# VectorE's work of a step in another order: where the statistics, the dots and the last normalisation stand between the low parts of G

## The edit

`dots` can be done in parts. In a step VectorE's order becomes: `statistics1` follows the low part of chunk 2 instead of preceding it; one graph's dots come before `aggregate1`, and the other three follow the low part of chunk 3; `statistics2` moves behind the low part of chunk 4, `aggregate2` and `centre2` behind that of chunk 5, `finish2` behind that of chunk 6. The waits move along. No operation is added or removed, and the other engines' programs stay as they are.

```diff
--- before.py
+++ after.py
@@ -540,13 +540,13 @@
         def _(dve):
             dve.wait_ge(s_id, 5)
 
-            def dots(m, g, l):
+            def dots(m, g, l, qs=range(GPI)):
 
                 if l:
                     dve.wait_ge(x_done, GPI * (m - ITEMS + 1))
                 if l == 2:
                     dve.wait_ge(s_rows2, 16 * 6)
-                for q in range(GPI):
+                for q in qs:
                     if l == 0:
                         dve.wait_ge(x0_done, GPI * m + q + 1)
                     for a in range(2):
@@ -755,9 +755,7 @@
                 n, nxt, far, last, prev = at(l, i, 0), at(l, i, 1), at(l, i, 2), at(l, i, 3), at(l, i, -1)
                 feat, new = input_group(l, i, 3), input_group(l, i, 4)
                 for c in range(KH):
-                    if c == 2 and nxt is not None:
-                        dve.wait_ge(bn1, GPI * (nxt + 1))
-                    if c == 3 and prev is not None:
+                    if c == 5 and prev is not None:
                         dve.wait_ge(bn2, GPI * (prev + 1))
                     if c == 5 and new is not None:
                         dve.wait_ge(in_bn, GPI * (new + 1))
@@ -778,27 +776,30 @@
                             residual2(prev, 1 - p)
                         if nxt is not None:
                             residual(nxt, group(l, i, 1), 1 - p)
+                    if c == 2:
+                        if nxt is not None:
                             statistics1(nxt, 1 - p)
-                    if c == 2:
+                            dve.wait_ge(bn1, GPI * (nxt + 1))
+                        if last is not None:
+                            dots(last, group(l, i, 3), layer(l, i, 3), range(1))
                         if nxt is not None:
                             aggregate1(nxt)
                         if last_of_layer(l, i):
                             w1_lo(l + 1, 0, 2)
+                    if c == 3:
                         if first_of_layer(l, i):
                             w2_lo(l, 4, 5)
                         if last is not None:
-                            dots(last, group(l, i, 3), layer(l, i, 3))
+                            dots(last, group(l, i, 3), layer(l, i, 3), range(1, GPI))
+                    if c == 4:
                         if prev is not None:
                             statistics2(prev, 1 - p)
-                    if c == 3 and prev is not None:
-                        aggregate2(prev)
-                        centre2(prev, group(l, i, -1), 1 - p, layer(l, i, -1))
-                    if c == 4:
-                        if prev is not None:
-                            finish2(prev, group(l, i, -1), layer(l, i, -1))
                         if new is not None:
                             statistics0(new)
                     if c == 5:
+                        if prev is not None:
+                            aggregate2(prev)
+                            centre2(prev, group(l, i, -1), 1 - p, layer(l, i, -1))
                         if new is not None:
                             aggregate0(new)
                             mask(new)
@@ -806,8 +807,11 @@
                             w1_lo(l + 1, 2, 5)
                         if first_of_layer(l, i):
                             w2_lo(l, 5, KH)
-                    if c == 6 and new is not None:
-                        scale_mask(new)
+                    if c == 6:
+                        if prev is not None:
+                            finish2(prev, group(l, i, -1), layer(l, i, -1))
+                        if new is not None:
+                            scale_mask(new)
                     if c == KH - 1:
                         if l == 1 and isinstance(i, int) and i == ITEMS - 2:
                             add_rows(2)
```

## The program it belongs to

```python
h = jnp.maximum(_layernorm(x), 0.0)
x = h
for l in range(3):
    si, sj = x @ attn_w[l, :d], x @ attn_w[l, d:]
    scores = si[:, :, None] + sj[:, None, :] + attn_b[l]
    scores = jnp.where(scores >= 0, scores, 0.2 * scores)
    attn = softmax(jnp.where(mask, scores, -jnp.inf))
    h = layernorm(x + jnp.einsum('bij,bjd->bid', attn, x), g1[l], beta1[l])
    ff = gelu(h @ W1[l] + b1[l]) @ W2[l] + b2[l]
    x = layernorm(h + ff, g2[l], beta2[l])
out = x_input + x
```

## Where the time went without the edit

| what | value |
|---|---|
| time, median of 3 runs | 1390.94 us (1390.1 to 1391.72) |
| profiled execution, its own time | 1388.28 us |
| its span | 1386.3 us |
| granted TensorE clock, mean | 0.984 |
| busy: PE | 1259.2 us (91%) |
| busy: DVE | 1258.3 us (91%) |
| busy: ACT | 990.4 us (71%) |
| busy: POOL | 552.8 us (40%) |
| chain that ended last, by engine | DVE 49%, issue 21%, PE 16%, ACT 10% |

### One profiled run, no edit

One profiled execution on the slowest core, in us unless ns is written; L12 is line 12 of the kernel. 1 busy time (PEld: TensorE's weight loads), 2 busy tenths in 40 slices (PEclk: granted clock), 3 DMA queues, 4 the chain that ended last, 5 costly groups with the idle time before them and its releaser, 6 DMA issues.

```text
span 1386.3 us, 26643 instructions
## 1 busy us (share of the span) xinstructions
PE 1259.2 (91%) x7880; PEld 1116.0 (80%) x7880; DVE 1258.3 (91%) x3123; ACT 990.4 (71%) x1758; POOL 552.8 (40%) x541
## 2 busy tenths in 40 slices
PE   1799989998999989999999999998999998999997
PEld 1688878887888878888888888887888878888886
DVE  6899999999999999989998998999889898899877
ACT  3777887778777876776677677776766677666673
POOL 3353334333433343333234333333455344554453
PEclk9899999999999999999999999999999999999999
DMA  6211111011200012000000000000112111111102
GB/s 182 60 33 45 41 33 36 30 53 30 99 9 8 16 30 91 8 15 8 8 8 15 8 8 17 9 9 9 46 39 68 38 38 38 45 58 48 38 31 76
DMA packets 58474, 51.30 MB, mean 37 GB/s; under 512 B 13616, under 2 KB 51376, under 8 KB 58416
## 3 DMA queue, kind: packets, MB, share of 16 engines
q1 hardware_dynamic: 44880, 38.17, 8.9%
q10 hardware_dynamic: 13536, 12.42, 3.3%
HBM read 42.09 MB, written 8.48 MB: 36 GB/s over the span
## 4 chain that ended last, share of the span: by engine, by line
DVE 49%; issue 21%; PE 16%; ACT 10%; DVEq 3%; ACTq 1%; DMA 1%; POOL 0%; SPq 0%
DVE Glo L649 8%; PE F L925 8%; DVE junk L556 6%; DVE r L659 5%; PE U L900 5%; DVE st L638 4%; DVE st L676 4%; DVE t L604 3%; DVE F L670 3%; DVE t L611 2%; DVE ssc L592 2%; DVE r L631 2%; ACT Ghi L481 2%; ACT G L479 2%; ACT Hhi L454 2%
## 5 line engine op out<-in xcount | busy, mean ns | idle before, releaser
L925 PE MATMUL F<-W2hi,Ghi 128*128 128x256 f32 x1536 | 440.7, 287 | 64.6 <-DVE Glo L649 60.7
L479 ACT ACTIVATE G<-U,b1c 128x512 f32<-128x512 f32 x384 | 264.5, 689 | 312.5 <-PE U L900 299.6
L925 PE MATMUL F<-W2hi,Glo 128*128 128x256 f32 x1536 | 429.9, 280 | 0.0
L925 PE MATMUL F<-W2lo,Ghi 128*128 128x256 f32 x1536 | 429.8, 280 | 0.0
L925 PEld LDWEIGHTS F<-W2hi,Ghi 128*128 128x128 f32 x1536 | 290.1, 189 | 103.1 <-DVE Glo L649 69.3
L649 DVE TENSOR_TENSOR Glo<-G,Ghi 128x512 fp32r<-128x512 f32 x288 | 227.5, 790 | 82.3 <-ACT Ghi L481 70.8
L925 PEld LDWEIGHTS F<-W2lo,Ghi 128*128 128x128 f32 x1536 | 290.9, 189 | 11.6
L925 PEld LDWEIGHTS F<-W2hi,Glo 128*128 128x128 f32 x1536 | 291.2, 190 | 0.0
L900 PE MATMUL U<-Hhi,W1hi 128*128 128x512 f32 x768 | 259.5, 419 | 19.6 <-ACT Ghi L481 19.3
L481 ACT ACTIVATE Ghi<-U,b1c 128x512 fp32r<-128x512 f32 x384 | 263.1, 685 | 0.0
L900 PE MATMUL U<-Hhi,W1lo 128*128 128x512 f32 x768 | 240.5, 395 | 0.0
(11 more groups left out here) (67 smaller groups left out, 1814.2 us busy)
## 6 DMA issues: line engine op xcount, KB each, us to landing
xin<-in_x_dram SPq DMA_DIRECT2D x32, 512.0 KB, 3.8
t<-sj_dram ACTq DMA_DIRECT2D x46, 256.0 KB, 3.2
out_dram<-xs SPq DMA_DIRECT2D x15, 512.0 KB, 4.6
adjin<-in_adj_dram SPq DMA_DIRECT2D x16, 256.0 KB, 3.9
W1raw<-in_L_gnn_W_dram SPq DMA_DIRECT2D x3, 1024.0 KB, 8.3
W2raw<-in_L_gnn_W_dram SPq DMA_DIRECT2D x3, 1024.0 KB, 10.8
rows<-in_L_gnn_attn_w_dram SPq DMA_DIRECT2D x3, 256.0 KB, 5.0
rows<-in_L_gnn_g_dram SPq DMA_DIRECT2D x6, 128.0 KB, 4.8
```

What stands on the lines that cost most here:

```text
L479: nc.scalar.activation(G[:, c % 2, :], U[:, c % 2, :], ACT.Gelu, bias=b1c[:, l, c:c + 1]).then_inc(gelu_done, 1)
L925: last = nc.tensor.matmul(F[:, p, b, d0:d0 + D], g[:, toks], w[:, c, :], start=(c == 0 and q % PER == 0 and at_ == 0), stop=(c == KH - 1 a ...
```

## Timing with the edit

Run time went up by 10.9%.

| | median us | ratio to before (95% interval) |
|---|---|---|
| before | 1390.52 | 1 |
| after | 1541.9 (1541.32 to 1543.14) | 1.109 (1.1071 to 1.1109) |

A forecast was written before the change was run, and what follows sets the result against it. VectorE was taken to bound the kernel where the change acts. Stalls adding 27 us in layer 0 and 18 us each in layers 1 and 2, about 60 us in sum, gave 1451 us, range 1405 to 1490.

The forecast's parts named there:

- VectorE bounds the kernel, without slack in layer 0: In layer 0 a step takes 28.2 us without VectorE idle time of note, so a new stall there lengthens the step.
- The wait before chunk 4's low part: VectorE, after aggregate1: 5.4 us of latency against some 3 us of work, so it stands about 2.5 us each step.
- Stretched operations fall better in the new order: Layer 0: growth of up to 2.5 us a step is taken as 1.7, 27 us over 16 steps.
- Layer 1's old wait of 1.44 us pays for part of it: Layer 1: VectorE's idle 1.44 us before chunk 6's low part mostly goes; a step grows about 1.1 us, 18 us.
- Layer 2 like layer 1: Layer 2 was taken to grow as layer 1 does, by 18 us.
- The later `aggregate2` holds back GpSimd's rstd and the low part of H: On GpSimd, a delay from the moved aggregate2, counted as added risk with no size in the sum.
- TensorE's wait of 0.66 us for the low part of chunk 3 goes: Layer 1: bringing the low parts of chunks 2 and 3 forward should remove TensorE's wait of 0.66 us.
- The other side: VectorE's stretched operations leave GpSimd's way, near 0.9 us a step comes back, about 1348 us; chance of faster 0.09.

## Looking back

### Why the prediction had the direction and missed the size

The main cause, in layers 0 and 1: the new order leaves 2.7 us of VectorE work in a latency of 5.7 us, so VectorE, which bounds the kernel there, stands 3.0 us in each step before the low part of chunk 4. The latency runs from `aggregate1` on VectorE through `rstd1` on GpSimd (2.4 us) and `normalise1` and gelu 4 on ScalarE. With `normalise1` moved behind gelu 4, and nothing else touched, the kernel took 1464.8 us instead of 1541.9, and a step of layer 0 29.2 us instead of 32.1; the same move on the kernel before took 1389.9, no change.

The second cause is that VectorE's last normalisation (`finish2`) ran into GpSimd's row of low parts: with its input in PSUM instead of SBUF the kernel took 1486.7 us.

Both edits together took 101 of the 151 us away, but next to nothing in layer 2 (31.6 us a step, after 31.8, before 29.3). There a third chain is as long as the first: GpSimd's final addition waits for the later `finish2`, the low part of chunk 7 comes behind the addition, and ScalarE's gelu 1 waits for that low part (4.64 us in one step). The addition put later alone gave 3 us, since the first wait then takes its place. With all three edits, and with the first statistics back in their old place, a step of layer 2 took 28.5 us and the kernel 1386.9. That these two limits stand side by side in layer 2 follows from the runs together; what part the first statistics had in the last step is not shown.

The old order with the same three edits takes 1379.8, so all but some 7 us of the loss lies in these causes; those 7 us are in layer 0 (28.7 us a step instead of 28.1) and were not followed further. How much of the 151 us belongs to each can't be said more closely, since the gains overlap (77 and 55 alone, 101 together).

Point by point:

- *VectorE bounds the kernel, without slack in layer 0.* Right. The 3.0 us went whole into layer 0's step, and nearly all of it came out (32.1 to 29.2 us) when `normalise1` moved.
- *The wait before chunk 4's low part is the latency less the work in it, 5.4 - 3 = 2.5 us.* Right in mechanism for layers 0 and 1, 0.5 us short: the latency is 5.7 us, and the low part and six dots are 2.7 us of work. Over those 32 steps that is 16 of the 91 us by which the sum was short (151 us instead of 60). In layer 2 the wait stood elsewhere.
- *Stretched operations fall better in the new order, so layer 0 grows by 1.7 us and not 2.5.* This is the step that failed most. They fell worse. VectorE's busy time over the kernel rose by 38.8 us: `finish2` took 64.2 us more, and the first product of `h_rows` (the normalised rows times the first norm's gain) and the copy of the scores gave only 52.4 back. Layer 0 grew by 3.9 us a step: 3.0 of wait and 0.9 more of work, where the prediction had 0.8 less (mostly the mask, 1.36 us instead of 0.65). Over 16 steps that difference is 27 us.
- *Layer 1's old wait of 1.44 us pays for part of it, so it grows by 1.1 us.* The old wait did go, to 0.22 us, but it had been of use: GpSimd made part of the low part of H in it (810.34 to 813.71 in the trace before, VectorE idle from 811.3 to 812.8). Now VectorE's idle time lies where GpSimd has nothing to do (831.3 to 834.3, GpSimd idle from 831.0 to 837.5), and it meets most of GpSimd's row with `finish2`, 4.82 us instead of 1.67. The step grew by 3.1 us: what the old wait paid, the stretched work took back.
- *Layer 2 like layer 1.* It grew by 2.6 us a step, and by a way that the prediction does not have: the late addition on GpSimd, told above. Putting it behind the low part of chunk 7 took 109 us of waits away (ScalarE's from 90.2 to 28.2, TensorE's from 60.3 to 13.2) and only 3 us of time, as the predicted wait then showed in its place (3.3 us in one step). So that wait was there too, hidden behind another of nearly the same length.
- *The later `aggregate2` holds back GpSimd's rstd and the low part of H: a risk, not in the sum.* It belonged in the sum, by another way than I thought: TensorE waits little for that low part (15.7 us in all), but the delay packs GpSimd's four long operations together beside `finish2`, and in layer 2 the later `finish2` holds back the addition.
- *TensorE's wait of 0.66 us for the low part of chunk 3 goes.* It went, and bought nothing: TensorE got 2.25 us for `normalise1` and 0.40 us for the low part of chunk 2 in its place.
- *The other side: VectorE's stretched operations move out of GpSimd's way, about 1348 us.* The opposite happened. Even the new order with the three edits and the first statistics back gives 1386.9 us.

A wrong expectation on the way belongs to the same account: the part of the change that brings the low parts of chunks 2 and 3 forward and splits the dots, without the later second normalisation, took 1458.6 us where I expected 1375. VectorE then comes to chunk 3 before ScalarE has done its exps and gelu 3, and waits 1.25 us in layer 0 and 2.53 in layer 1. An order of VectorE's work has to be laid beside ScalarE's order chunk by chunk, not only at the one place where the wait is expected.

### What to carry to other kernels

An in-order engine hides a round trip through other engines only by the work that stands between its two ends; before moving work, measure the latency of each round trip and add up what is left in it, and do it for every position that the move touches. When work moves on an engine that shares SBUF with another, look at what the other engine runs at the new place: idle time that coincided with it was not waste. Putting one of two SBUF inputs into PSUM freed the operation from that (3.6% on after, where it was held up). And when taking a wait away gains nothing, that doesn't clear it: in layer 2 two chains of nearly the same length stood side by side, and each hid what the other cost.

### What the runs showed of the hardware that was not expected

A row of short VectorE operations beside a row of GpSimd operations loses at most of them: three of `finish2`'s four pieces took about 1.5 us instead of 0.48 us, so 1.67 us of work took 4.82. The one piece that took 0.47 us began at 843.37, in GpSimd's gap from 843.17 to 843.76, so each of the others seems to have waited for one of GpSimd's instructions (1.3 to 1.7 us each). With one input in PSUM all four took 0.47 us with GpSimd's low part of H running beside them. Operations as small as 128x4 are held as well: the copy of the scores took 1.26 us beside GpSimd's low part (790.66, layer 1 of the kernel before) and 0.20 us alone.
